# Routed tiles of 128 rows: first layer with the rows held, hidden activations turned by TensorE

## What was changed

The 7 narrow tiles are computed in another form; the 16 wide ones keep theirs. The first layer now holds the turned rows and moves w1 by 512 columns: 12 products into banks 2 and 3 in place of 48 of 128 columns into banks 2 to 5. Its result has the rows on the partitions, so gelu is taken once per bank in full precision, TensorE turns it in eight transposes into banks 4 and 5 after the second layer of tile j - 1, ScalarE copies the high halves from there and VectorE, not GpSimd, subtracts to get the low halves. The counts that semaphores are waited for follow from this (`parts_before` and its kin).

```diff
@@ -315,6 +315,22 @@
 
             return HALVES if ORDER[j] < WIDE else 1
 
+        def is_wide(j):
+
+            return halves(j) == HALVES
+
+        def parts_before(j):
+
+            return sum(KF // 2 if is_wide(i) else 2 for i in range(j))
+
+        def wide_parts_before(j):
+
+            return sum(KF // 2 for i in range(j) if is_wide(i))
+
+        def narrow_parts_before(j):
+
+            return sum(2 for i in range(j) if not is_wide(i))
+
         def uses(j, h):
 
             return sum(1 for i in range(j) if halves(i) > h)
@@ -737,16 +753,18 @@
                 wait_from(pool, sem("layer2_done"), g.n - 1)
                 width = 2 * halves(g.n) * P
                 for q in parts:
-                    pool.wait_ge(sem("gelu"), g.n * (KF // 2) + (q + 1))
+                    pool.wait_ge(sem("gelu"), parts_before(g.n) + q + 1)
                     s = slice(q * width, (q + 1) * width)
                     nc.gpsimd.tensor_tensor(h_lo[g.par][:, s], hf[q][:, 0:width],
                                             h_hi[g.par][:, s].bitcast(F32), ALU.subtract).then_inc(sem("h_split"), 1)
 
             def tile_step(g):
-                split_h(g, range(3))
+                if is_wide(g.n):
+                    split_h(g, range(3))
                 if has_next(g, 2):
                     rstd_rows(g.n + 2)
-                split_h(g, [3])
+                if is_wide(g.n):
+                    split_h(g, [3])
 
 
             pool.wait_ge(sem("b3_in"), 16)
...
@@ -995,10 +1013,25 @@
                 wait_from(act, sem("layer2_done"), j - 1)
                 width = 2 * halves(j) * P
                 for q in parts:
-                    act.wait_ge(sem("layer1_done"), j * 4 + (q + 1))
-                    wait_from(act, sem("h_split"), (j - 1) * 4 + (q + 1))
+                    act.wait_ge(sem("layer1_done"), parts_before(j) + q + 1)
+                    if j > 0:
+                        act.wait_ge(sem("h_split"), wide_parts_before(j) - KF // 2 + q + 1)
                     nc.scalar.activation(h_hi[g.par][:, q * width:(q + 1) * width], bank[2 + q][:, 0:width], ACT.Gelu)
                     nc.scalar.activation(hf[q][:, 0:width], bank[2 + q][:, 0:width], ACT.Gelu).then_inc(sem("gelu"), 1)
+
+            def gelu_narrow(g):
+                j = g.n
+                wait_from(act, sem("layer2_done"), j - 1)
+                for c in range(2):
+                    act.wait_ge(sem("layer1_done"), parts_before(j) + c + 1)
+                    act.wait_ge(sem("h_split"), wide_parts_before(j) - KF // 2 + c + 1)
+                    nc.scalar.activation(hf[c][:, :], bank[2 + c][:, :], ACT.Gelu).then_inc(sem("gelu"), 1)
+
+            def high_hidden(g):
+                for c in range(2):
+                    act.wait_ge(sem("h_turned"), narrow_parts_before(g.n) + c + 1)
+                    nc.scalar.copy(h_hi[g.par][:, c * F // 2:(c + 1) * F // 2], bank[4 + c][:, :]).then_inc(
+                        sem("hT_hi"), 1)
 
             def keep_y(g):
                 act.wait_ge(sem("layer2_done"), g.n + 1)
@@ -1010,7 +1043,13 @@
                 if not (isinstance(g.n, int) and g.n == 1):
                     keep_y(g.plus(-2))
                 split_w2(g.n - 1)
-                if has_next(g, 1):
+                if not is_wide(g.n):
+                    gelu_narrow(g)
+                    high_w1_first(g.n + 1)
+                    high_rows(g.n + 1)
+                    high_w1(g.n + 1, [1])
+                    high_hidden(g)
+                elif has_next(g, 1):
                     gelu(g, range(3))
                     high_w1_first(g.n + 1)
                     high_rows(g.n + 1)
@@ -1540,6 +1579,14 @@
                                             msplit[:, lo - HW:lo - HW // 2].bitcast(F32), ALU.subtract).then_inc(
                         sem("w2_split"), 1)
 
+            def low_hidden(g):
+                wait_from(dve, sem("layer2_done"), g.n - 1)
+                for c in range(2):
+                    dve.wait_ge(sem("hT_hi"), narrow_parts_before(g.n) + c + 1)
+                    f = slice(c * F // 2, (c + 1) * F // 2)
+                    nc.vector.tensor_tensor(h_lo[g.par][:, f], bank[4 + c][:, :], h_hi[g.par][:, f].bitcast(F32),
+                                            ALU.subtract).then_inc(sem("hT_split"), 1)
+
             def tile_step(g):
                 low_w2(g.n - 1, parts=[0])
                 if has_next(g, 1):
@@ -1549,6 +1596,8 @@
                     prepare(g.n + 1)
                 if has_next(g, 2):
                     rows_stats(g.n + 2)
+                if not is_wide(g.n):
+                    low_hidden(g)
 
 
             def second_rows():
@@ -1852,11 +1901,20 @@
 
             def layer1(j):
                 pe.wait_ge(sem("m_split"), j + 1)
+                if is_wide(j):
+                    layer1_wide(j)
+                else:
+                    layer1_narrow(j)
+
+            def layer1_wide(j):
                 width = halves(j) * P
                 for q in range(KF // 2):
                     if q % 2 == 0:
                         pe.wait_ge(sem("w1_split"), j * 2 + q // 2 + 1)
-                    wait_from(pe, sem("gelu"), (j - 1) * 4 + (q + 1))
+                    if j > 0 and (is_wide(j - 1) or q < 2):
+                        pe.wait_ge(sem("gelu"), parts_before(j - 1) + q + 1)
+                    elif j > 0:
+                        pe.wait_ge(sem("hT_split"), narrow_parts_before(j - 1) + q - 1)
                     for m in (2 * q, 2 * q + 1):
                         f = slice(m * P, (m + 1) * P)
                         to = bank[2 + q][:, (m % 2) * width:(m % 2 + 1) * width]
@@ -1866,6 +1924,25 @@
                                                  (mT_hi[:, s], mT_lo[:, s]), k == 0, k == KD - 1)
                     last.then_inc(sem("layer1_done"), 1)
 
+            def layer1_narrow(j):
+                for c in range(2):
+                    pe.wait_ge(sem("w1_split"), j * 2 + c + 1)
+                    pe.wait_ge(sem("gelu"), parts_before(j - 1) + c + 1)
+                    f = slice(c * F // 2, (c + 1) * F // 2)
+                    for k in range(KD):
+                        s = slice(k * P, (k + 1) * P)
+                        last = split_product(nc.tensor, bank[2 + c][:, :], (mT_hi[:, s], mT_lo[:, s]),
+                                             (m1h[:, k, f], m1l[:, k, f]), k == 0, k == KD - 1)
+                    last.then_inc(sem("layer1_done"), 1)
+
+            def turn_hidden(j):
+                for c in range(2):
+                    pe.wait_ge(sem("gelu"), parts_before(j) + c + 1)
+                    for i in range(KF // 2):
+                        last = nc.tensor.transpose(bank[4 + c][:, i * P:(i + 1) * P], hf[c][:, i * P:(i + 1) * P],
+                                                   ident[:, :])
+                    last.then_inc(sem("h_turned"), 1)
+
             def layer2(g):
                 j = g.n
                 m2h, m2l = m2[j == TILES - 1]
@@ -1874,8 +1951,10 @@
                     for m in range(KF):
                         if h == 0 and m % (KF // 2) == 0:
                             pe.wait_ge(sem("w2_split"), j * 2 + m // (KF // 2) + 1)
-                        if h == 0 and m % 2 == 0:
-                            pe.wait_ge(sem("h_split"), j * 4 + (m // 2 + 1))
+                        if is_wide(j) and h == 0 and m % 2 == 0:
+                            pe.wait_ge(sem("h_split"), wide_parts_before(j) + m // 2 + 1)
+                        if not is_wide(j) and m % (KF // 2) == 0:
+                            pe.wait_ge(sem("hT_split"), narrow_parts_before(j) + m // (KF // 2) + 1)
                         at = m * halves(j) * P + h * P
                         s = slice(at, at + P)
                         last = split_product(nc.tensor, bank[1][:, h * D:(h + 1) * D],
@@ -1888,6 +1967,8 @@
                 if has_next(g, 1):
                     turn_tile(g.n + 1)
                 layer2(g.plus(-1))
+                if not is_wide(g.n):
+                    turn_hidden(g.n)
 
 
             pe.wait_ge(sem("bias_split"), 2)
...
```

More of the change, by code:

```diff
@@ L965, in high_rows @@
                 act.wait_ge(sem("m_turned"), j + 1)
-                wait_from(act, sem("layer1_done"), 4 * j)
+                wait_from(act, sem("layer1_done"), parts_before(j))
                 width = halves(j) * D
@@ L976, in high_w1_first @@
             def high_w1_first(j):
-                act.wait_ge(sem("layer1_done"), 4 * j)
+                act.wait_ge(sem("layer1_done"), parts_before(j))
                 high_w1(j, [0])
@@ L983, in split_w2 @@
                 if last:
-                    act.wait_ge(sem("layer1_done"), 4 * TILES)
+                    act.wait_ge(sem("layer1_done"), parts_before(TILES))
                 else:
@@ L1919, in _ @@
             steps_of_tiles(tile_step)
-            pe.wait_ge(sem("gelu"), TILES * (KF // 2))
+            pe.wait_ge(sem("gelu"), parts_before(TILES))
```

## The computation

```python
flat_ids = expert_indices.reshape(-1)        # 2048 tokens, 2 experts each
order = jnp.argsort(flat_ids)
bin_ids = flat_ids[order]
token_ids = order // TOP_K
xg = x_flat[token_ids]                       # 4096 routed rows of 256
y = jnp.zeros_like(xg)
for e in range(NUM_EXPERTS):                 # 8
    h = jax.nn.gelu(xg @ w1[e], approximate=False)   # w1: 256 x 1024
    y = jnp.where((bin_ids == e)[:, None], h @ w2[e], y)
w = expert_weights.reshape(-1)[order][:, None]
out = jnp.zeros((T, hs), x.dtype).at[token_ids].add(w * y)
```

## Where the time went without the edit

| | before |
|---|---|
| median of 3 runs | 1111.37 us |
| profiled execution's own time | 1111.77 us |
| its span | 1110.0 us |
| TensorE matmul busy | 1075.4 us (97%) |
| VectorE busy | 876.7 us (79%) |
| GpSimd busy | 619.6 us (56%) |
| ScalarE busy | 556.6 us (50%) |
| longest chain, by engine | PE 70%, DVE 11%, POOL 6%, issue 6% |
| granted TensorE clock | 0.99 |

### One profiled run, no edit

The page is one execution under the profiler, slowest core; times in us unless marked ns, Lnnn a source line. Parts: engine busy times, 40 slices in busy tenths (PEclk is TensorE's granted clock), DMA queues, the critical chain, the costliest instruction groups (busy, mean ns, idle before and its releaser), DMA issues.

```text
span 1110.0 us, 27266 instructions
## 1 busy us (share of the span) xinstructions
PE 1075.4 (97%) x6943; PEld 952.3 (86%) x6943; DVE 876.7 (79%) x2588; ACT 556.6 (50%) x1573; POOL 619.6 (56%) x951
## 2 busy tenths in 40 slices
PE   6899998999999989999999999999999999999997
PEld 5667776888888879999999998888888888888886
DVE  4897777888888865887777866888888888888883
ACT  4666663434434456787777763434333343433332
POOL 3564332566666555776767653556556555565432
PEclk9999999999999999999999999999999999999997
DMA  6767764122212316767777731222222222221100
GB/s 172 221 204 227 228 203 143 49 70 78 73 61 73 107 59 213 239 217 246 226 244 236 230 112 44 62 63 78 69 66 73 69 70 70 69 82 63 50 22 22
DMA packets 134536, 136.04 MB, mean 123 GB/s; under 512 B 16492, under 2 KB 120392, under 8 KB 134472
## 3 DMA queue, kind: packets, MB, share of 16 engines
q1 hardware_dynamic: 129752, 126.10, 36.0%
q0 software_dynamic: 3072, 8.39, 2.2%
q10 hardware_dynamic: 1648, 0.80, 0.3%
HBM read 97.10 MB, written 38.14 MB: 122 GB/s over the span
## 4 chain that ended last, share of the span: by engine, by line
PE 70%; DVE 11%; POOL 6%; issue 6%; DMA 3%; ACT 2%; SPq 1%; POOLq 0%; DVEq 0%; ACTq 0%
PE bank L88 18%; PE bank L90 18%; PE bank L89 18%; PE bank L1785 8%; DVE msplit L1531 3%; POOL rstd L361 3%; PE bank L1800 2%; DMA wraw<-in_L_ffn_w_dram 2%; DVE stats L348 2%; PE bank L1730 1%; PE bank L1741 1%; DVE msplit L1538 1%; POOL veps L358 1%; DVE mxn L368 1%; DVE xn L368 1%
## 5 line engine op out<-in xcount | busy, mean ns | idle before, releaser
L88 PE MATMUL bank<-wsplit,xT_lo 128*128 128x512 f32 x512 | 208.6, 407 | 0.9 <-ACT my L1007 0.9
L89 PE MATMUL bank<-wsplit,xT_hi 128*128 128x512 f32 x512 | 203.1, 397 | 0.0
L90 PE MATMUL bank<-wsplit,xT_hi 128*128 128x512 f32 x512 | 202.8, 396 | 0.0
L1428 DVE SCALAR_TENSOR_TENSOR even<-bank,gw,even 128x256 f32<-128x256 f32 x320 | 153.1, 478 | 29.5 <-PE bank L90 27.2
L659 POOL TENSOR_TENSOR aT_lo<-aT,aT_hi 128x256 fp32r<-128x256 f32 x126 | 94.1, 747 | 137.7 <-ACT aT L914 136.6
L742 POOL TENSOR_TENSOR h_lo<-hf,h_hi 128x512 fp32r<-128x512 f32 (+1 forms) x92 | 140.3, 1549 | 21.7 <-ACT hf L1001 21.4
L909 ACT CAST aT_hi<-bank 128x256 fp32r<-128x256 f32 x190 | 71.2, 375 | 128.5 <-PE bank L1785 126.4
L90 PEld LDWEIGHTS bank<-wsplit,xT_hi 128*128 128x128 f32 x512 | 96.5, 189 | 23.1
L88 PE MATMUL bank<-mT,msplit 128*128 128x256 f32 (+1 forms) x368 | 103.9, 282 | 6.0 <-issue 3.5
L88 PE MATMUL bank<-gnn_hi,aT_lo 128*128 128x256 f32 x384 | 108.8, 283 | 0.9 <-DVE aT_lo L1369 0.9
L90 PE MATMUL bank<-gnn_hi,aT_hi 128*128 128x256 f32 x384 | 108.6, 283 | 0.0
(11 more groups left out here) (218 smaller groups left out, 3219.9 us busy)
## 6 DMA issues: line engine op xcount, KB each, us to landing
wraw<-in_L_ffn_w_dram SPq DMA_DIRECT2D x92, 512.0 KB, 4.7
kept<-st SPq DMA_DIRECT2D x64, 192.0 KB, 1.9
xa<-in_x_dram SPq DMA_DIRECT2D x64, 128.0 KB, 2.1
vin<-kept SPq DMA_DIRECT2D x64, 128.0 KB, 2.1
xin<-in_x_dram SPq DMA_DIRECT2D x64, 128.0 KB, 2.3
out_dram<-xo SPq DMA_DIRECT2D x64, 128.0 KB
routed_x<-zeros SPq DMA_DIRECT2D x22, 256.0 KB, 2.2
adjin<-in_adj_dram SPq DMA_DIRECT2D x64, 64.0 KB, 2.0
```

Of the source, the lines that this page charges most:

```text
L88: pe.matmul(out, lhs_lo, rhs_hi, start=first, stop=False)
L89: pe.matmul(out, lhs_hi, rhs_lo, start=False, stop=False)
L90: return pe.matmul(out, lhs_hi, rhs_hi, start=False, stop=last)
L1428: nc.vector.scalar_tensor_tensor(out=dst[:, :], in0=bank[EXPERT_BANK[c]][:, h * D:(h + 1) * D], scalar=gw[g.par][:, e:e + 1], in1=start[:, ...
```

## Forecast, written ahead of the run

TensorE was taken to bound the routed tiles. Per narrow tile, 0.5 us kept against 0.9 us of transposes and perhaps 0.2 us of copies gave 7 x (0.4 to 0.7) = 3 to 5 us lost: 1114.5 us, range 1105 to 1119.

## Measured

The edit cost 0.55% of the run time.

The changed kernel takes 1116.97 us (median of 13 runs, 1114.65 to 1119.67) against 1111.3 us before (13 runs, 1109.69 to 1114.09): ratio 1.0055, 95% interval 1.0046 to 1.0065. It is 5.7 us slower. The span of its profiled execution is 1115.5 us (before 1110.0), and that execution took 1117.19 us.

The account below looks back on a forecast made before the run.

Parts of the forecast that it names:

- The sign: Whole kernel: the change was forecast to make it slower, by 3 to 5 us.
- The likeliest class, within 0.5%: Whole kernel: time within 0.5% of before, chance 0.55; slower by over 0.5% had 0.30, faster by over 0.5% 0.15.
- the sum: Seven narrow tiles: 0.4 to 0.7 us lost on each, 3 to 5 us in all.
- a wait of 2 us: TensorE, after the narrow first layer: through at 592.4, it would wait 2 us for the next tile's normalised rows.
- 0.5 us kept: Narrow first layer on TensorE: of 2.5 us saved, about 0.5 us a tile is kept.
- 0.9 us of transposes: TensorE, behind the second layer: eight added transposes of the hidden activations take 0.8 to 0.9 us a tile.
- The term that was too small: ScalarE's two added copies, ahead of keeping y: may cost 0.2 us more where they delay the next casts.
- the first layer would be quicker in large pieces: Narrow first layer on TensorE: 12 products of 512 columns take about 2.8 us, against 5.31 us for 48 of 128.
- The strongest way to the other side: GpSimd does less, so normalised rows come earlier, TensorE never waits and the time is 1100 us; no separate chance given.

## Review

### Why the prediction was right, and where a term was off

- The forecast was 1114.5 us, in a range of 1105 to 1119, with a loss of 3 to 5 us. Measured: 1116.97 us, 5.7 us more than 1111.3 us. The sign and the range held. The likeliest class, within 0.5%, did not quite: the ratio is 1.0055 (1.0046 to 1.0065). The loss lies above the 3 to 5 us of the sum, and the forecast stood at the low end of that.
- **The main cause of the outcome.** The narrow tile's first layer got shorter, from 5.31 us to 2.9 us, but TensorE then waits 2.0 us for the next tile's normalised rows (0.9 us in the first of the seven), 12.9 us over seven tiles where there was no such wait. The rows are ready 4.80 us after the first layer starts (4.82 before), because that chain runs from ScalarE's casts of w2 through VectorE and GpSimd, and the change touches none of it. So 0.40 us a tile is kept (1.5 us in the first). The eight transposes of the hidden activations come on top with 0.79 us, on TensorE, where every us counts. These three terms were forecast, and from the rows that bear on them: a wait of 2 us, 0.5 us kept, 0.9 us of transposes.
- **The test of it.** With the rows turned in the middle of the second layer, and VectorE's w2 work ahead of the normalisation, that wait is gone, and in this order the new first layer is faster than the old one: by 5.7 us in the medians (1113.09 against 1118.76 us), and by 3.0 us where w2 is loaded earlier as well and the new form's hidden activations are turned in the middle too (1110.42 against 1113.41 us). The intervals against the kernel before overlap in both pairs, so the size is not sharp, but the traces agree (198.90 against 206.94 us for six groups of three tiles, and 195.36 against 201.07). In the order of the change it is 5.7 us slower. So the loss is not in the form of the layer but in what stands behind it. The moved order has costs of its own (it made the old kernel 5 to 10 us slower, 1118.76 against 1109.16 us in the medians), so no kernel tried beat the one before: the best, which also loads w2 ahead of the rows, took 1110.42 us against 1110.74 us.
- **The term that was too small.** ScalarE's two added copies, which write the high halves of the turned hidden activations, were put at 0.2 us a tile. They stand between the end of a second layer and the keeping of y; the casts behind them came late, and TensorE reached the second wide tile of the group 0.41 us later (3.36 us for the narrow second layer, not 2.95), with some 0.2 us of short gaps beside it, 0.6 us in all. Putting the hidden transposes ahead of the second layer, so that the copies fall into ScalarE's idle time, took 0.52 us off a group at full clock (33.65 to 33.13 us). With 0.6 us in place of 0.2, the loss in such a group is 0.99 us (-0.40 + 0.79 + 0.60). The forecast took 0.4 to 0.7 us for each of seven alike; its own terms, 0.4 and 0.2, add up to 0.6 at most. Nor were the tiles alike: over the six groups the loss was 4.1 us without the low clock, since the first one gained 0.2 us and two of the kernel before had waits of their own.
- **What the sum left out.** The clock. In two of six groups of the profiled execution the granted clock fell close to half behind the new wait, and the group took 35.13 and 35.17 us and not 33.65, 3.0 us in all. The Trainium skill, page "TensorE: Matmul & The Clock Gate", section "HAM oscillation — how this bites in real kernels", tells of a kernel whose waits let the clock fall again in each turn of its loop; its waits are of about 3 to 5 us. This trace agrees in kind, with 0.52 granted from 463.90 to 467.30 us, but behind a wait of only 2.0 us, and in two of six groups and not in each. How much of the 5.7 us the clock makes up is not settled. In the profiled pair it comes out about even: the kernel before ran its last stretch at 0.64 and lost 2.9 us there (16.92 against 14.01 us for the same 49 products). The mean granted clock over 13 runs was 0.992, and 0.993 in 21 runs of the kernel before on another chip. That the forecast range held although this term was missing is in part luck.
- That the first layer would be quicker in large pieces held too, at 3.1 us for 12 products of 512 columns up to the next product, where no wait follows them, against 5.31 us for 48 of 128. The same skill, page "Perfetto Trace Analysis", section "Matmuls", says that larger matmuls are more efficient than smaller ones; the trace agrees for the layer alone.
- The strongest way to the other side was that less work on GpSimd would bring the normalised rows earlier. It did not: GpSimd's busy time in a group fell from 24.1 to 19.4 us, and the rows came as late as before.

### What to carry to other kernels

When work on the bounding engine shrinks, look at what stands right behind it in its queue and when its input is ready: a gain beyond that slack turns into a wait (here the slack was 0.5 us and the gain 2.2). Here the work added to the bounding engine was paid in full (0.79 us), and so were copies added on an engine that was just in time (0.52 us). A control that puts the old code into the new order is worth its run: without it, an order that costs 5 to 10 us by itself would have hidden that the new layer gains 3 to 6 us in it. What the turning and VectorE's new order cost, each by itself, was not run.

### What the runs showed that was not expected

- A wait of 2 us on TensorE cost more than its length in two of six groups: the products behind it ran near half clock for some 3 us (0.52 granted), 1.5 us more a group. With the hidden transposes put right behind the wait as well, this struck four of five groups, and the mean granted clock of the runs was 0.986 and not 0.992. Why it strikes some groups and not others the runs do not show.
- An order changed for one engine moved loads: with the rows turned in the middle of the second layer, the load of w2, which stands in the program behind one that waited for VectorE, was issued 7.5 and not 6.5 us after the first layer's start. In that step ScalarE then stood 1.56 us for it and TensorE 1.69 us for the rounded rows.
- The clock also moved the profiled times where nothing had changed: 2.9 us in the last 17 us of the kernel before. A difference of a few us between two single executions has to be followed to the stretch it comes from.
